# Late reads at the ends of batches, a modulation spread over ticks, and a rounding shared with GpSimd

**Profile.** One profiled execution on the slowest core, in us unless ns is written; L12 is line 12 of the kernel. 1 busy time (PEld: TensorE's weight loads), 2 busy tenths in 40 slices (PEclk: granted clock), 3 DMA queues, 4 the chain that ended last, 5 costly groups with the idle time before them and its releaser, 6 DMA issues.

```text
span 1810.5 us, 38442 instructions
## 1 busy us (share of the span) xinstructions
PE 1583.8 (87%) x13744; PEld 1173.8 (65%) x13744; DVE 1153.4 (64%) x1811; ACT 904.9 (50%) x2232; POOL 1231.3 (68%) x1010
## 2 busy tenths in 40 slices
PE   6699999987999999999999966878888867599998
PEld 5456656665878787878788853324344425499997
DVE  7778898875444444444445545889999998633332
ACT  5678888842433333333344437544444435455553
POOL 4647777631566666666687734999999996456664
PEclk9899999985999999999999988999999998599999
DMA  6004444337444343434365452001111235388885
GB/s 211 24 30 128 146 131 133 105 115 253 107 96 112 94 112 94 114 92 115 94 170 146 109 153 78 1 27 30 28 41 41 88 115 186 127 255 263 256 260 148
DMA packets 148865, 218.53 MB, mean 121 GB/s; under 512 B 49144, under 2 KB 109200, under 8 KB 143568
## 3 DMA queue, kind: packets, MB, share of 16 engines
q1 hardware_dynamic: 115296, 132.26, 23.0%
q0 software_dynamic: 33392, 83.82, 18.6%
HBM read 144.02 MB, written 72.00 MB: 119 GB/s over the span
## 4 chain that ended last, share of the span: by engine, by line
PE 40%; POOL 29%; issue 14%; DVE 9%; ACT 2%; DMA 2%; POOLq 0%; DVEq 0%; ACTq 0%; SPq 0%
PE ps L789 37%; POOL BIG L2397 15%; POOL XD L2547 5%; DVE BIG L1368 4%; POOL BIG L2558 3%; POOL BIG L2557 3%; POOL BIG L2535 3%; DMA BIG<-HB,BIG 2%; DVE BIG L1920 2%; PE ps L906 1%; ACT BIG L1966 1%; PE ps L1155 1%; ACT BIG L2269 0%; PE ps L966 0%; PE ps L1228 0%
## 5 line engine op out<-in xcount | busy, mean ns | idle before, releaser
L789 PE MATMUL ps<-BIG 128*128 128x256 f16 (+9 forms) x11304 | 1291.1, 287 | 133.3 <-DVE BIG L1898 33.7
L789 PEld LDWEIGHTS ps<-BIG 128*128 128x128 f16 (+3 forms) x11304 | 971.3, 101 | 412.3 <-issue 113.8
L2397 POOL TENSOR_TENSOR BIG<-BIG 128x256 f16<-128x256 f32 (+6 forms) x548 | 740.1, 1386 | 332.9 <-ACT BIG L1966 321.6
L1966 ACT ACTIVATE BIG<-BIG 128x512 f16<-128x512 f32 (+3 forms) x543 | 326.3, 660 | 241.3 <-DVE BIG L1368 185.7
L1368 DVE TENSOR_TENSOR BIG<-BIG 128x512 f16<-128x512 f32 (+10 forms) x342 | 282.1, 834 | 216.6 <-ACT BIG L1966 181.7
L1966 ACT ACTIVATE BIG<-ps 128x64 f32<-128x64 f32 (+6 forms) x687 | 238.7, 420 | 175.7 <-PE ps L1086 88.7
L1368 DVE TENSOR_TENSOR BIG<-ps,BIG 128x512 f32<-128x512 f32 (+2 forms) x389 | 276.4, 773 | 13.3 <-PE ps L789 12.0
L1368 DVE TENSOR_TENSOR BIG<-BIG,ps 128x512 f32<-128x512 f32 (+2 forms) x149 | 98.9, 664 | 248.0 <-PE ps L789 168.5
L1920 DVE TENSOR_REDUCE BIG<-BIG 128x160 f32<-128x2560 f32 x64 | 183.1, 2861 | 0.0
L2535 POOL DMA_INDIRECT BIG<-HB,BIG x109 | 109.2, 1002 | 70.5 <-DVE BIG L1368 39.2
L2547 POOL DMA_INDIRECT XD<-BIG x70 | 120.5, 1722 | 28.6 <-issue 14.9
(11 more groups left out here) (149 smaller groups left out, 956.1 us busy)
## 6 DMA issues: line engine op xcount, KB each, us to landing
WD<-BIG SPq DMA_DIRECT2D x80, 256.0 KB
BIG<-in_v SPq DMA_DIRECT2D x32, 512.0 KB
BIG<-in_w SPq DMA_DIRECT2D x24, 512.0 KB
BIG<-WD SPq DMA_DIRECT2D x32, 384.0 KB, 7.7
HB<-BIG SPq DMA_DIRECT2D x64, 128.0 KB, 2.5
WG<-BIG SPq DMA_DIRECT2D x32, 256.0 KB
BIG<-WD SPq DMA_DIRECT2D x16, 512.0 KB, 5.1
XD<-X SPq DMA_DIRECT2D x32, 128.0 KB, 2.5
```

Of the source, the lines that this page charges most:

```text
L789: return e.matmul(o, lhsT, rhs, start=start, stop=stop, skip_group_check=True)
L1966: return e.activation(o, i, ACT.Copy)
L2397: return e.tensor_tensor(o, a, b, op)
```

**Timings so far.**

| what | value |
|---|---|
| median of 3 runs | 1813.47 us |
| profiled execution, its time | 1812.34 us |
| span of its trace | 1810.5 us |
| TensorE busy (PE) | 1583.8 us, 87% |
| VectorE busy (DVE) | 1153.4 us, 64% |
| ScalarE busy (ACT) | 904.9 us, 50% |
| GpSimd busy (POOL) | 1231.3 us, 68% |
| TensorE busy, 20 to 40 us and 40 to 60 us (first norm) | 15.97 and 12.38 of 20 us |
| TensorE busy, 200 to 240 us (first attention) | 38.49 of 40 us |
| TensorE and ScalarE busy, 1080 to 1100 us (second attention's norm) | 13.31 and 16.12 of 20 us |

**Reference program.**

```python
mod = (_silu(L0_c) @ L0_wmod).reshape(8, 6, 1, -1)      # layer 0; the same with L1 in layer 1
sa, ca, ga, sb, cb, gb = (mod[:, 0], ..., mod[:, 5])
ga = (2 * (ga >= 0) - 1) * jnp.maximum(jnp.abs(ga), 0.25)
h = _layernorm(x) * (1 + ca) + sa
x = x + ga * _L0_attn_ref(h, ...)

def _L0_attn_ref(query, W_Q, W_K, W_V, W_O):            # q and k: one number a head and token
    q, k = tanh(q) * (PI / 4), tanh(k) * (PI / 4)
    cos_KV = jnp.cumsum(cos(k) * V, axis=1)
    sin_KV = jnp.cumsum(sin(k) * V, axis=1)
    heads = cos(q) * cos_KV + sin(q) * sin_KV
    heads = heads / (cos(q) * cumsum(cos(k)) + sin(q) * cumsum(sin(k)) + EPS)
    return jnp.einsum('deh,bthe->btd', W_O, heads)

h = _layernorm(x) * (1 + ca) + sa                        # layer 1, its own modulation
x = x + ga * _L1_attn_ref(h, L1_attn_w_qkvw, L1_attn_w_out)
```

**Change tried.** The load of the output weight moves ahead of the second layer's modulation matrix. The second part of the first layer's modulation (16 products) is issued one product a tick, in ticks 9 to 24, and not all in tick 12; the gates move to tick 27 and the gate products to ticks 34 to 37. In the last tile of a batch the two sine reads come after the remainders of the heads and the spread (the value rows times cosine and sine of k) of a later tile. In the norm of the second attention GpSimd rounds the odd tiles, which ScalarE did, and ScalarE keeps the even ones.

```diff
--- before.py
+++ after.py
@@ -215,7 +215,7 @@
         PARTS = ((0, 0, 4), (0, 4, 12), (1, 0, 6), (1, 6, 12))
         A_TICKS = NT + 8
 
-        T_PART, T_GATES, T_GB = 12, 15, (22, 23, 24, 25)
+        T_PART, T_GATES, T_GB = range(9, 25), 27, (34, 35, 36, 37)
 
         T_ROUND, T_PIECES = (4, 14, 15, 18, 19), (5, 16, 24)
 
@@ -560,8 +560,8 @@
             e.dma_start(WM0[:, :, 512:1536], m0[:, :, 512:1536]).then_inc(ld_mw[1], 16)
             load_x(4, 24, 32)
             e.dma_start(shaped(wst[:, 64:2112], (2, 1024)), wv_in.rearrange("(k p) n -> p k n", p=128)).then_inc(ld_w[1], 16)
+            e.dma_start(shaped(wst[:, 2112:4160], (8, 256)), wo_in.rearrange("(k p) n -> p k n", p=128)).then_inc(ld_w[1], 16)
             e.dma_start(WM1[:, :, :], m1).then_inc(ld_mw[2], 16)
-            e.dma_start(shaped(wst[:, 2112:4160], (8, 256)), wo_in.rearrange("(k p) n -> p k n", p=128)).then_inc(ld_w[1], 16)
 
             def convert_load(l, c):
                 st = M[0].st if l else cv_st
@@ -796,17 +796,18 @@
                     last = e.transpose(pT[:, l, k, :], CS[:, l, k * 128:(k + 1) * 128], ident[0:8, 0:8])
             last.then_inc(s["cT_ps"], 1)
 
-            def mod_columns(part):
+            def mod_columns(part, half=None):
                 l, a, b = PARTS[part]
                 pe.wait_ge(s["cT"], 1)
                 pe.wait_ge(ld_mw[min(part, 2)], 16)
                 if part:
                     pe.wait_ge(s["modc"], min(part + 1, 3))
                 w = (WM0, WM1)[l]
-                for blk in range(a, b):
-                    for k in range(2):
-                        m = mm(pc[:, blk, :], w[:, k, 128 * blk:128 * blk + 128], cT[:, l, k, :], k == 0, k == 1)
-                m.then_inc(s["modc_ps"], 1)
+                for n in range(2 * (b - a)) if half is None else (half,):
+                    blk, k = a + n // 2, n % 2
+                    m = mm(pc[:, blk, :], w[:, k, 128 * blk:128 * blk + 128], cT[:, l, k, :], k == 0, k == 1)
+                if half is None or half == 2 * (b - a) - 1:
+                    m.then_inc(s["modc_ps"], 1)
 
             def by_batch(o, l, first, n, b):
 
@@ -859,8 +860,8 @@
 
             mod_columns(0)
             for t in range(A_TICKS):
-                if t == T_PART:
-                    mod_columns(1)
+                if t in T_PART:
+                    mod_columns(1, T_PART.index(t))
                 if t in T_GB:
                     p = T_GB.index(t)
                     pe.wait_ge(s["konst"], KONST)
@@ -1445,7 +1446,7 @@
             mod_columns(0)
             for t in range(A_TICKS):
                 ahead(t + AHEAD)
-                if t == T_PART + 1:
+                if t == T_PART[-1] + 1:
                     mod_columns(1)
                 if t == T_KEYS:
                     keys_lo(0)
@@ -1461,8 +1462,8 @@
                                             modT[:, 0, kk, b:b + 1], ALU.mult, ALU.add).then_inc(s["v_d"], 1)
 
 
-            def spread(i):
-                for hf in range(1 if by_act(i) else 2):
+            def spread(i, halves):
+                for hf in halves:
                     dve.wait_ge(s["V_ps"], 2 * i + hf + 1)
                     for j, q in ((0, QC), (1, QS)):
                         if i >= 2:
@@ -1476,9 +1477,9 @@
             dve.wait_ge(s["modc_ps"], 2)
             dve.wait_ge(s["w_lo"], 17)
             dve.wait_ge(s["lo"], NT)
-            spread(0)
+            spread(0, range(2))
             divide(0)
-            spread(1)
+            spread(1, range(2))
             keys_lo(1)
 
             def heads_lo(i):
@@ -1520,14 +1521,22 @@
                 if i >= 2:
                     dve.wait_ge(s["hdT_ps"], 2 * (i - 2) + 2)
                 tm = TM[i % 2]
-                for j, q in ((0, QC), (1, QS)):
+
+                def read(j, q):
                     for hf in range(2):
                         tt(heads_of(tm[:, j, hf * 512:hf * 512 + 512]), heads_of(ps[2 * j + hf][:, :]),
                            bc(q[:, i, 8 * hf:8 * hf + 8], 2, 64), ALU.mult).then_inc(s["rd"], 1)
+
+
+                read(0, QC)
+                if i % 4 != 3:
+                    read(1, QS)
                 if i:
                     heads_lo(i - 1)
                 if i + 2 < NT:
-                    spread(i + 2)
+                    spread(i + 2, range(1 if by_act(i + 2) else 2))
+                if i % 4 == 3:
+                    read(1, QS)
                 dve.wait_ge(s["rd"], 4 * i + 4)
                 tt(tm[:, 0], tm[:, 0], tm[:, 1], ALU.add).then_inc(s["hd"], 1)
                 if i == 0:
@@ -2254,7 +2263,7 @@
                 if 0 <= n < 16:
                     project(0, n)
                 n = t - N_FOURTH
-                if 0 <= n < NT:
+                if 0 <= n < NT and n % 2 == 0:
                     by, k = vr_by(n)
                     act.wait_ge(s[by], k)
                     copy(place1(HF[n // 16][0], n), vr1[n % 4].rearrange("p k (h t) -> p k h t", h=4)).then_inc(s["n_hi"], 1)
@@ -2504,7 +2513,7 @@
                                 pool.wait_ge(*row_stored(i, i // 8))
                                 pool.wait_ge(s["hT_ps"], at(l, "hT_ps") + i - 7)
                             e.tensor_copy(hp[:, 0, :], m_.HR[i % 4]).then_inc(s["hs_hp"], 1)
-                            pool.wait_ge(s["hs_hp"], row_no_pool[l][i])
+                            pool.wait_ge(s["hs_hp"], NT // 2 + row_no_pool[l][i])
                         else:
                             pool.wait_ge(s["hs_hi"], at(l, "hs_hi") + row_no_act[l][i])
                         tt(hp[:, 1, :], m_.HR[i % 4], hp[:, 0, :], ALU.subtract).then_inc(s["hs_lo"], 1)
@@ -2623,7 +2632,14 @@
                     products(0)
                 n = t - N_FIFTH
                 if 0 <= n < NT:
-                    pool.wait_ge(s["n_hi"], n + 1)
+                    if n % 2:
+
+                        by, k = vr_by(n)
+                        pool.wait_ge(s[by], k)
+                        e.tensor_copy(place1(HF[n // 16][0], n), vr1[n % 4].rearrange("p k (h t) -> p k h t", h=4)).then_inc(s["hs_hp"], 1)
+                        pool.wait_ge(s["hs_hp"], n // 2 + 1)
+                    else:
+                        pool.wait_ge(s["n_hi"], n // 2 + 1)
                     tt(place1(HF[n // 16][1], n), vr1[n % 4].rearrange("p k (h t) -> p k h t", h=4), place1(HF[n // 16][0], n),
                        ALU.subtract).then_inc(s["n_lo"], 1)
 
```

**Outcome.** Change in run time: -0.45%.

| | before | after |
|---|---|---|
| median of 8 runs, us | 1813.84 | 1808.37 (1802.59 to 1812.08) |
| ratio to before, 95% interval | | 0.9955 [0.994, 0.997] |
| span of the profiled execution, us | 1810.5 | 1806.7 |
| TensorE busy, 200 to 240 us | 38.49 of 40 | 39.31 of 40 |

The change is faster, by 5.5 us in the medians and by 8.2 us (5.4 to 10.9) by the ratio, where the sum gave 12.5 us.

What follows compares the result with a forecast made beforehand. TensorE was taken to pace the first attention, pausing every fourth tile for VectorE; waits of VectorE and ScalarE were to shorten the first norm. Sum: 1813.5 - 9.8 - 3.3 + 0.5 = 1801 us, range 1795 to 1806.

Steps and rivals of the forecast that it cites:

- Step one: First attention, last tile of each batch: later sine reads start the output product 1.22 us sooner, 9.8 us over eight batches.
- Step two: First norm: two overlapping waits removed, about 4.3 us, less a loss for late gate products; net 3 to 4 us.
- the term for the gate products: First norm: gate products in ticks 34 to 37 partly precede the second half's tanh; 2 us off, about 1 us back.
- the term for the waits: First norm: VectorE's 4.28 us wait and ScalarE's 3.21 us wait for the output weight overlap, one gain of about 4.3 us.
- Step three: Second attention's norm: odd tiles' rounding (0.46 us) leaves a place outside the loop; no gain, up to 1 us lost.
- The way to no gain that was named: Each of 16 ticks grows 0.43 us (6.9 us), late sine reads delay next batch's sums as much as they free; about 1816 us.

**Why the prediction had the right way and too large a sum.**

The forecast was 1801 us, 12.5 us less than before: 9.8 us from the late reads and 3.3 us from the first norm, with 0.5 us taken off for the second attention's norm.

**The main cause of the measured outcome is the late sine reads**, which in the last tile of each batch of the first attention move behind other work of VectorE. Put alone into the kernel before, they give the ratio 0.9965 [0.9949, 0.9981], about 6.3 us; all the rest of the change without them gives 0.9992 [0.9975, 1.0008]. The two multiply to 0.9957, and the whole change measured 0.9955 [0.994, 0.997], about 8.2 us.

**Step one, 9.8 us from the late reads: the mechanism was right, the size was off.** The prediction took 1.22 us for each of eight batches, since two reads of 0.61 us leave the way of the output product. The timeline of the kernel before has, 186 to 196 us:

```profile
187.15 1.04 PE L906 MATMUL ps<-ident,BIG 128*128 128x128 f32 x8
...
194.91 0.61 PE L789 MATMUL ps<-ident,MC 128*128 128x128 f16 x8
```

From the turn of heads to the output product it took 192.28 - 187.15 = 5.13 us before and 189.35 - 185.42 = 3.93 after, 1.20 us less. But the prediction looked only at the wait ahead of this product and not at the product behind it. The row scales' product writes the bank that ScalarE's sixteen scaled copies read; they take 3.39 us behind the value products and end at 192.47 us, and the change does not move them against these products. TensorE waits 0.38 us there and loses the overlap with the output product: 2.63 us lay between the starts of the two products before (192.28 to 194.91), 3.18 after (189.35 to 192.53), 0.55 us given back. 1.20 - 0.55 = 0.65 us, and the seven batches ahead of the last lost 4.51 us together, 0.64 each. With the scales' product moved behind the next sums, the same stretch was 3.81 us shorter again, 0.54 a batch, which is the part given back.

The last batch gave more than was forecast: 8.16 us between the last two turns before, 5.30 after. TensorE's pause fell from 2.39 to 1.20 us, and the output product behind it ran in 2.78 and not 4.45 us. These 1.67 us are TensorE's clock, which the prediction did not have. Two windows, first of the kernel before and then of that after (length; busy us and instructions of PE, PEld, DVE, ACT, POOL; granted clock, DMA share, GB/s), show it: the second part of that product before, at a granted clock of 0.54, and the whole of it after, at 1.00:

```profile
384.60:387.00 2.40, 2.40 (x15) 1.76 (x13) 0.49 (x1) 0.00 (x0) 0.00 (x0) 0.54 0.00 0
```

```profile
376.40:379.00 2.60, 2.54 (x24) 2.30 (x25) 2.57 (x4) 0.00 (x0) 0.00 (x0) 1.00 0.00 0
```

All three profiles with early reads have the pause of 2.39 us and 4.40 to 4.45 us for the product, all four with late reads 1.20 and 2.78 us. Together the loop gave 4.51 + 1.19 + 1.67 = 7.37 us, not 9.8, and the 1.67 us of it are luck.

**Step two, net 3.3 us from the first norm: the gain was larger than forecast, and the term for the gate products, 2 us off, was mis-sized and priced by the wrong thing.** The prediction took two overlapping waits, ScalarE's for the output weight and VectorE's for the modulation, as 4.3 us; the first spread came 8.74 us sooner. VectorE's rows by tile divide that: 0.94 us were there at the first tile (14.81 and 13.87 us), ahead of anything that the change touches, and 0.96 at the tenth (26.23 and 25.27); the waits gave 5.05 us up to the eleventh tile (32.47 and 26.46); another 3.5 us come from one long VectorE operation of the kernel before that the prediction did not have, shown in the last section; 0.8 us were lost again on the way to the first spread. So the term for the waits was about right. Then the prediction took 2 us off for the late gate products, by TensorE's time for them. TensorE's time was not the price. ScalarE's copies of these products stand in its program ahead of the rounding of the first spread. The last two products were issued behind the second tile's values, so ScalarE waited 6.51 us until 64.72 us, with the first spread's rounding, whose input was there from about 59 us, behind it in the queue. GpSimd's remainders followed at 66.51, and TensorE stood still for 5.42 us until 71.15. Of the 8.74 us, 3.58 were left at the first sums. By the Trainium skill, page "PSUM — Partial Sum Buffer", section "Engine vs sequencer instructions", the queues of ScalarE, VectorE and GpSimd are strict FIFO (first in, first out); the trace agrees, with 6.51 us spent in front of an operation that was ready.

The rest went by TensorE's clock. The windows of the kernel after, around the first sums and the first tiles:

```profile
66.00:72.00 6.00, 0.85 (x3) 0.33 (x4) 1.39 (x3) 5.94 (x9) 4.49 (x4) 0.80 0.00 0
72.00:76.00 4.00, 4.00 (x11) 1.43 (x10) 2.00 (x5) 3.14 (x7) 2.34 (x3) 0.50 0.00 0
...
88.00:92.00 4.00, 4.00 (x14) 2.28 (x14) 2.99 (x5) 1.20 (x2) 0.00 (x0) 0.50 0.00 0
```

and of the kernel before:

```profile
66.00:72.00 6.00, 3.35 (x10) 1.31 (x11) 4.61 (x9) 4.12 (x6) 3.93 (x4) 0.78 0.00 1
72.00:76.00 4.00, 3.11 (x40) 1.72 (x38) 3.93 (x7) 2.09 (x3) 1.42 (x2) 0.90 0.00 0
...
88.00:92.00 4.00, 2.76 (x12) 1.73 (x13) 3.93 (x8) 1.20 (x2) 0.36 (x1) 0.73 0.05 19
```

TensorE was busy for 0.85 of 6 us and came back at the lower of its two levels (0.50 is 1.2 GHz): the first sums took 3.57 us and not 1.89. From the first sums to the third turn it took 38.44 us and not 35.30, which uses up 3.1 of the 3.58 us and leaves 0.44. The size of this loss varies: the two other kernels with this norm and the same pause of 5.42 us took 36.75 and 37.07 us for the stretch, 1.5 and 1.8 us more, while the four without that pause took 35.29 to 35.31. With the gate products three ticks sooner, and nothing else changed, the first sums ran in 1.89 us, the stretch took 35.31 us, and the third turn came at 103.60 us and not at 109.59. That kernel had the ratio 0.9934 [0.9913, 0.9956], whose interval overlaps that of the change, so this is shown at the loop's start and not in the time.

**Step three, nothing from GpSimd's rounding of the odd tiles in the second attention's norm: right.** ScalarE's rounding of an odd tile was followed by a wait for TensorE, so it was not in the loop of that pipeline. Alone, in the kernel before, it measured 1.0003 [0.9986, 1.0019], so the 0.5 us that the sum set against it are below what these runs resolve, and the stretch from the gate products to the first maximum took 66.43 us against 66.48.

**The way to no gain that was named**, longer ticks in the first norm and late reads that hold up the next batch's sums, did not come about. A modulation product a tick took 0.43 us, as said, and VectorE's modulations out of PSUM still followed each other at 1.18 us (21.46, 22.65 and 23.83 us). The late reads ended at 185.62 + 4.87 = 190.49 us, ahead of the next batch's sums at 192.99.

**What stays open.** The first experts took 623.2 us in the profile before and 628.2 in that after. A kernel with all of the change and the gate products sooner took 621.5 us there, so the change alone does not explain it. The four profiles with late reads have 621.5 to 628.2 us, the three without 622.0 to 623.2. Ten executions with the late reads alone ran from 1798.08 to 1806.32 us. What sets this spread was not tried.

**What to carry to other kernels.**

When a wait is shortened, follow the engine to its next instruction and ask what that one waits for: here a second releaser, 3.39 us of ScalarE's copies, took back 0.55 of 1.20 us a batch. When work is moved to later, price not its own time but what stands behind its consumers in their queues: 0.6 us of products held ScalarE for 6.51 us. And a gain ahead of a loop is to be checked behind the loop's start: here TensorE paused 5.42 us in front of it, came back at a granted clock of 0.50, and the 8.74 us were 0.44 at the third turn.

**What the runs showed of the hardware that was not expected.**

In the first norm of the kernel before, one of eight tiny VectorE operations takes 3.86 us; it lies inside an unbroken run of GpSimd operations and ends with it. The timeline, 34 to 50 us:

```profile
37.80 11.97 POOL L2397 TENSOR_TENSOR BIG<-BIG 128x256 f16<-128x256 f32 x19
...
41.34 0.29 DVE L1387 SCALAR_TENSOR_TENSOR nmr<-stat,rstd 128x4 f32<-128x4 f32 x1
...
45.93 3.86 DVE L1387 SCALAR_TENSOR_TENSOR nmr<-stat,rstd 128x4 f32<-128x4 f32 x1
```

In the kernels with the old norm that ran later it was 3.86 us again, twice. With the modulation by ticks GpSimd's runs there are shorter, and all eight together take 1.8 us and not 5.3. The 8.74 us by which the first spread came sooner hold about 3.5 us of this: in VectorE's rows by tile the kernel after has a lead of 5.96 us ahead of that operation (45.10 and 39.14) and of 9.48 us past it (49.71 and 40.23). This was read from rows and not tried by itself. By the Trainium skill, page "SBUF — State Buffer", section "SBUF: two separate sides", VectorE and GpSimd share a pair of ports as an exclusive lock that is held for a whole instruction. If it was this lock, it held VectorE for longer than one instruction: one operation of the run takes 11.97 / 19 = 0.63 us, and 3.86 us are about six of them. But the operation at 41.34 us, of the same kind and inside the same run, took 0.29 us, so what held the later one stays open.
